# Four-layer language tower on one core: q and k projected in packed tiles, attention loads and stores of the first chunks reordered between two DMA queues

**Trace summary.** One profiled execution on the slowest core, in us unless ns is written; L12 is line 12 of the kernel. 1 busy time (PEld: TensorE's weight loads), 2 busy tenths in 40 slices (PEclk: granted clock), 3 DMA queues, 4 the chain that ended last, 5 costly groups with the idle time before them and its releaser, 6 DMA issues. The chain is left out here.

```text
span 3067.5 us, 37055 instructions
## 1 busy us (share of the span) xinstructions
PE 2536.7 (83%) x11736; PEld 1354.1 (44%) x11737; DVE 2154.8 (70%) x3002; ACT 1903.9 (62%) x2685; POOL 1603.9 (52%) x989
## 2 busy tenths in 40 slices
PE   6759999899998899959957874996699996549996
PEld 3423433333333343412234444995322221549995
DVE  2699999989998899737646535113777773577775
ACT  1399999999999999816723541442257772024442
POOL 2279999999999999900020110453101111117774
PEclk9889999999999999969977985997779997669997
DMA  3410000000000000141105203673411100228884
GB/s 107 141 34 0 1 0 0 11 0 1 0 0 11 1 0 1 41 85 49 39 11 106 65 24 108 170 177 91 124 46 49 47 19 2 90 84 231 228 229 139
DMA packets 118774, 196.58 MB, mean 64 GB/s; under 512 B 33522, under 2 KB 87984, under 8 KB 116528
## 3 DMA queue, kind: packets, MB, share of 16 engines
q1 hardware_dynamic: 93076, 161.34, 18.2%
q0 software_dynamic: 24320, 31.71, 4.8%
q10 hardware_dynamic: 1244, 1.87, 0.2%
HBM read 151.72 MB, written 44.50 MB: 64 GB/s over the span
## 5 line engine op out<-in xcount | busy, mean ns | idle before, releaser
L804 PE MATMUL mk_total<-mk_buf,ident 128*128 128x512 f32 x1824 | 809.0, 598 | 108.5 <-ACT mk_buf L671 79.8
L781 POOL TENSOR_TENSOR mk_buf<-mk_buf,mk_neg_max 128x2048 f32<-128x2048 f32 x134 | 608.2, 4565 | 0.0
L804 PEld LDWEIGHTS mk_total<-mk_buf,ident 128*128 128x128 f32 x1824 | 341.1, 190 | 571.5 <-issue 377.1
L720 DVE SCALAR_TENSOR_TENSOR mk_lowest<-mk_buf,tab,mk_lowest 128x1024 f32<-128x1024 f32 x418 | 537.8, 1287 | 48.8 <-ACT mk_buf L665 15.3
L1196 DVE TENSOR_REDUCE a_top<-a_slot 128x2 f32<-128x1024 f32 (+3 forms) x384 | 417.8, 1120 | 165.1 <-PE a_slot L1080 104.4
L1162 ACT ACTIVATE a_pt<-a_score 128x512 f32<-128x512 f32 (+3 forms) x768 | 371.2, 560 | 179.5 <-PE a_score L1101 109.8
L665 ACT ACTIVATE mk_buf<-keys,tab 128x1024 f32<-128x1024 f32 x382 | 449.9, 1228 | 18.6 <-PEq L439 18.6
L1080 PE MATMUL a_slot<-a_ks,a_qs 72*128 72x512 bf16 (+4 forms) x768 | 244.0, 395 | 78.5 <-DMA a_ks<-k_pieces 61.1
L675 ACT ACTIVATE mk_buf<-mk_buf,tab 128x1024 f32<-128x1024 f32 x268 | 291.6, 1135 | 19.3 <-POOL mk_buf L781 19.3
L1049 POOL CAST a_top_all<-a_top 128x16 bf16<-128x16 f32 x48 | 9.5, 198 | 538.4 <-PE a_score L1101 326.7
L1705 POOL DMA_INDIRECT m_sums<-m_e_y,m_put x120 | 190.5, 1587 | 115.9 <-ACT m_e_y L1848 78.3
(11 more groups left out here) (332 smaller groups left out, 3976.7 us busy)
## 6 DMA issues: line engine op xcount, KB each, us to landing
m_e_w<-in_moe_w SPq DMA_DIRECT2D x120, 579.0 KB, 4.3
a_ks<-k_pieces SPq DMA_DIRECT2D x144, 64.0 KB, 2.6
a_qs<-q_pieces SPq DMA_DIRECT2D x132, 64.0 KB, 2.5
q_pieces<-p_piece SPq DMA_DIRECT2D x72, 96.0 KB, 1.9
a_ks<-k_pieces SPq DMA_DIRECT2D x36, 192.0 KB
a_qs<-q_pieces SPq DMA_DIRECT2D x33, 192.0 KB
m_sums<-mk_scaled SPq DMA_DIRECT2D x16, 384.0 KB, 4.7
k_pieces<-p_piece SPq DMA_DIRECT2D x64, 96.0 KB, 1.9
```

Of the source, the lines that this page charges most:

```text
L720: nc.vector.scalar_tensor_tensor(out=out, in0=pair(q)[:, j % 2, :], scalar=column(2, q, j % 2), in1=lowest[:] if j else snap[:], op0=ALU.s ...
L781: nc.gpsimd.tensor_tensor(pair(q), pair(q), neg_max[:, (n - 1) % 2, :].unsqueeze(1).to_broadcast([P, 2, W]), ALU.subtract).then_inc(off_po ...
L804: mm = nc.tensor.matmul(total[n % 2][:, w:w + 512], k["ident"][:], pair(q)[:, u, w:w + 512], start=p == 0 and u == 0, stop=False)
```

**Old kernel.**

| what | value |
|---|---|
| median of 3 runs | 3069.03 us (3065.04 to 3070.14) |
| profiled execution | 3069.25 us, of which the span of the trace is 3067.5 us |
| PE busy | 2536.7 us (83%) |
| DVE busy | 2154.8 us (70%) |
| ACT busy | 1903.9 us (62%) |
| POOL busy | 1603.9 us (52%) |
| moved by DMA | 196.58 MB, 64 GB/s on average |

**Computes.**

```python
h = tok_mlp(tok_embed[x])                        # embedding 768 -> 192 -> 192
# block 0: attention whose keys are log-sum-exp mixtures over 192 components per key element
keys = logsumexp_e(log N(k_e | mean, std) + log_mix)
h = h + (softmax(q @ keys^T) / sqrt(192)) @ v @ Wproj + bproj         # q, k, v of layernorm(h), 12 heads of 16
# block 1: on layernorm(h): causal attention of 12 heads of 16, then 8 experts, top 2
h = h + ffn(layernorm(h))
# block 2: differential attention: 24 half heads of 8, pairs subtracted with lambda
h = h + diff_attention(layernorm(h))
# block 3: 16 experts, top 4, swiglu
h = h + moe(layernorm(h))
```

**Patch.** Four edits:

1. project_qkv packs channels into full tiles of 128 partitions. In the second and third call q and k together are 384 channels, three tiles per sequence: 12 items in place of 16. In the first call q of two sequences is three tiles: 6 items in place of 8; the third of them holds the last 64 channels of both sequences, in four matmuls of 64 columns of weights. Each piece is stored by one or two DMAs per copy, according to what the tile holds. The weights of q and k are one tensor, the biases too.
2. mixture_keys no longer loads h back; this load becomes the first of `ahead` in a0.
3. attend issues its first loads in another order. In a0 and a1 SP doesn't wait for DVE's fill; ACT issues q of chunk 0 and all of chunk 1; SP issues k of chunk 0 and chunk 2; chunk 3 comes at SP's step 12, behind the first rows of maxima. In a2 the order is chunk 0, 1, 2 on SP, and chunk 3 at step 12.
4. `ahead` is issued one DMA a step from step 16 (32 in a2) on, and the loads of chunk 4 and later are put into the first half of their steps: in a0 and a1 three a step over four steps, all ahead of the rows of maxima.

```diff
@@ project_qkv
-        items = [("q", c, b) for c in range(2) for b in range(B)]
         if keys is None:
-            items += [("k", c, b) for c in range(2) for b in range(B)]
+            items = [("qk", c, b) for b in range(B) for c in range(3)]
+        else:
+            items = [("q", c, b) for b in range(0, B, 2) for c in range(3)]
+        def rows_of(what, c, b):
+            if what == "qk":
+                ends = [[(0, P, q_pieces, 0, b)], [(0, 64, q_pieces, P, b), (64, P, k_pieces, 0, b)], [(0, P, k_pieces, 64, b)]]
+                return ends[c]
+            return [(0, P, q_pieces, 0, b + c)] if c < 2 else [(0, 64, q_pieces, P, b), (64, P, q_pieces, P, b + 1)]
-                    for i in range(copies[what]):
-                        sp.wait_ge((hi_ready, mid_ready, lo_ready)[i % 3], n + 1)
-                        first = i * hd + c * hd // 2
-                        sp.dma_start(out[b, first:first + hd // 2, :, :].rearrange("d c (h s) -> (d c h) s", s=S),
-                                     piece[i % 3][:, n % R, :]).then_inc(pieces_out[n % R], 16)
+                    for i in range(3):
+                        sp.wait_ge((hi_ready, mid_ready, lo_ready)[i], n + 1)
+                        for lo, hi, to, first, batch in rows_of(what, c, b):
+                            for copy in range(i, to.shape[1] // hd, 3):
+                                rows = to[batch, copy * hd:(copy + 1) * hd, :, :].rearrange("d c (h s) -> (d c h) s", s=S)
+                                sp.dma_start(rows[first:first + hi - lo, :], piece[i][lo:hi, n % R, :]).then_inc(pieces_out[n % R], 16)
+                        elif what == "qk":
+                            mm = nc.tensor.matmul(out[:], wqk[:, h, c * P:(c + 1) * P], xT[0:HC, h, b * S:(b + 1) * S],
+                                                  start=h == 0, stop=h == 1)
+                    if what == "q" and c == 2:
+                        for h in range(2):
+                            mm = nc.tensor.matmul(out[64:P, :], wqk[:, h, P:C], xT[0:HC, h, (b + 1) * S:(b + 2) * S],
+                                                  start=h == 0, stop=h == 1)
@@ mixture_keys
-                sp.dma_start(h_words, h_home).then_inc(returned, 16)
                 sp.wait_ge(stored, 48 * 4)
-                sp.wait_ge(returned, 32)
+                sp.wait_ge(returned, 16)
@@ attend, loads_at
-        return [(j, n) for n in range(count) if n * span // count == i] if R <= j < CHUNKS else []
+        return [(j, n) for n in range(count) if n * (span // 2) // count == i] if R <= j < CHUNKS else []
@@ attend, sync
-                for j in range(R):
-                    sp.wait_ge(filled, j + 1)
+                def first(j):
+                    if K0 > FILL:
+                        sp.wait_ge(filled, j + 1)
                     for dst, src in blocks(j):
                         sp.dma_start(dst, src).then_inc(loaded[j], 16)
-                for to, source in ahead:
-                    sp.dma_start(to, source).then_inc(ahead_in, 16)
+                first(0)
+                if K0 > FILL:
+                    first(1)
+                first(2)
                 for g in range(G):
+                    if g == SLOTS + 4:
+                        first(3)
+                    if 2 * SLOTS * subs <= g < 2 * SLOTS * subs + len(ahead):
+                        to, source = ahead[g - 2 * SLOTS * subs]
+                        sp.dma_start(to, source).then_inc(ahead_in, 16)
@@ attend, scalar
+                if K0 == FILL:
+                    row = 0
+                    for qp, kp, length in runs:
+                        act.dma_start(qs[row:row + length * hd, 1, :], q_pieces[0, qp * hd:(qp + length) * hd, 1, :])\
+                            .then_inc(loaded[1], 16)
+                        act.dma_start(ks[row:row + length * hd, 1, :], k_pieces[0, kp * hd:(kp + length) * hd, 1, :])\
+                            .then_inc(loaded[1], 16)
+                        row += length * hd
```

More of the change, by code:

```diff
@@ L413, in sb @@
             return cx.enter_context(nc.sbuf_tensor(tag + name, shape, dt))
-        wq, wk, wv, bq, bk, bkp, bv = (k["par"][x] for x in ("wq", "wk", "wv", "bq", "bk", "bkp", "bv"))
+        wqk, wv, bqk, bkp, bv = (k["par"][x] for x in ("wqk", "wv", "bqk", "bkp", "bv"))
         R = 4
-        x = sb("x", [HC, R, S])
-        rest = sb("rest", [HC, R, S])
-        piece = [sb(f"piece{i}", [HC, R, S], BF16) for i in range(3)]
+        x = sb("x", [P, R, S])
+        rest = sb("rest", [P, R, S])
+        piece = [sb(f"piece{i}", [P, R, S], BF16) for i in range(3)]
         slot = [cx.enter_context(nc.psum_tensor(f"{tag}slot{i}", [P, 512], F32)) for i in range(4)]
@@ L425, in project_qkv, with sends @@
         ones_set = sem(tag + "ones_set")
[L427 removed]
         if keys is None:
[L429 removed]
+            items = [("qk", c, b) for b in range(B) for c in range(3)]
+        else:
+            items = [("q", c, b) for b in range(0, B, 2) for c in range(3)]
         splits = list(items)
[L431 removed]
+        def rows_of(what, c, b):
[3 more added lines that the diff above has]
+            return [(0, P, q_pieces, 0, b + c)] if c < 2 else [(0, 64, q_pieces, P, b), (64, P, q_pieces, P, b + 1)]
+        def sends(n):
+            return sum(to.shape[1] // hd for _, _, to, _, _ in rows_of(*splits[n]))
         def sent(n):
[L435 removed]
+            return 16 * sum(sends(m) for m in range(n % R, n, R))
         if keys is not None:
@@ L461, in _ @@
                 for r in range(R):
-                    sp.wait_ge(pieces_out[r], sent(len(splits) + r))
+                    sp.wait_ge(pieces_out[r], 16 * sum(sends(m) for m in range(r, len(splits), R)))
             @block.gpsimd
@@ L548, in whole @@
                         act.wait_ge(rest_ready, n - R + 1)
-                    nc.scalar.activation(x[:, n % R, :], slot[n % 4][0:HC, :], ACT.Identity,
-                                         bias=(bq if what == "q" else bk)[:, c:c + 1]).then_inc(ring.free[n % 4], 1)
+                    column = c if what == "qk" else c // 2
+                    nc.scalar.activation(x[:, n % R, :], slot[n % 4][:], ACT.Identity, bias=bqk[:, column:column + 1])\
+                        .then_inc(ring.free[n % 4], 1)
                 whole(0)
@@ L2023, in projection @@
         def projection(p):
-            loads = [(par[to][:], p[name]) for to, name in (("wq", "Wq"), ("wk", "Wk"), ("wv", "Wv"), ("bq", "bq"), ("bk", "bk"))]
+            loads = [(par[to][:], p[name]) for to, name in (("wqk", "Wqk"), ("wv", "Wv"), ("bqk", "bqk"))]
             return loads + [(par["bv"][:], p["bv"].partition_broadcast(P))]
@@ L2055, in mixture_keyed_attention @@
                        sum_factor=float(np.sqrt(np.float32(C))),
-                       ahead=output(d["mix"]) + projection(d["ffn"]) + affine(d["ffn"]["ln1_w"], d["ffn"]["ln1_b"]))
+                       ahead=[(h[:].rearrange("p t c -> p (t c)"), h_home)] + output(d["mix"]) + projection(d["ffn"]) + affine(d["ffn"]["ln1_w"], d["ffn"]["ln1_b"]))
                 project_out(nc, k, sem, "o0_", yT, h, h)
@@ L2136 @@
     bias = a["L0_attn_bqkv"].reshape(C, 3)
-    for i, n in enumerate("qkv"):
-        arrays[f"mix.W{n}"] = halves(w[:, :, i] if n == "v" else w[:, rows12, i])
+    arrays["mix.Wqk"] = halves(np.concatenate([w[:, rows12, 0], w[:, rows12, 1]], axis=1))
+    arrays["mix.Wv"] = halves(w[:, :, 2])
     bq, bk = bias[rows12, 0], bias[rows12, 1]
-    arrays["mix.bq"] = bq.reshape(2, HC).T
-    arrays["mix.bk"] = bk.reshape(2, HC).T
+    arrays["mix.bqk"] = np.stack([bq[0:P], np.concatenate([bq[P:C], bq[P:C]]), np.zeros(P, bq.dtype)], axis=1)
     arrays["mix.bk_packed"] = np.stack([bk[0:P], np.concatenate([bk[P:C], bk[P:C]])], axis=1)
@@ L2149 @@
     for g, p in (("ffn", "L0_ffn_"), ("diff", "L1_attn_")):
-        for i, n in enumerate("qkv"):
-            if g == "ffn":
-                wn, bn = a[p + "attn_qkv_w"][:, i * C:(i + 1) * C], a[p + "attn_qkv_b"][i * C:(i + 1) * C]
-            else:
-                wn, bn = a[p + "W" + n], a[p + "b" + n]
-            if n != "v":
-                rows = rows12 if g == "ffn" else rows24
-                wn, bn = wn[:, rows], bn[rows]
-            arrays[f"{g}.W{n}"] = halves(wn)
-            arrays[f"{g}.b{n}"] = bn if n == "v" else bn.reshape(2, HC).T
+        if g == "ffn":
+            wn = [a[p + "attn_qkv_w"][:, i * C:(i + 1) * C] for i in range(3)]
+            bn = [a[p + "attn_qkv_b"][i * C:(i + 1) * C] for i in range(3)]
+        else:
+            wn, bn = [a[p + "W" + n] for n in "qkv"], [a[p + "b" + n] for n in "qkv"]
+        rows = rows12 if g == "ffn" else rows24
+        arrays[f"{g}.Wqk"] = halves(np.concatenate([wn[0][:, rows], wn[1][:, rows]], axis=1))
+        arrays[f"{g}.bqk"] = np.concatenate([bn[0][rows], bn[1][rows]]).reshape(3, P).T
+        arrays[f"{g}.Wv"], arrays[f"{g}.bv"] = halves(wn[2]), bn[2]
```

19 lines of the change are left out of this document (9 added, 10 removed).

**Forecast.** No engine could give much in the mixture keys' loop; gains lay around it. Gains of 16.9 + 4.6 + 6.0 + 7.5 + 0.5 = 35.5 us, less 5.7 in cycles, took 3069.25 to 3039.5 us; range 3021 to 3057.

**Outcome.** The kernel now needs 0.77% less time.

Four runs of the changed kernel have a median of 3045.69 us (3041.48 to 3047.01), four of the kernel before 3068.53 us: a ratio of 0.9923, 95% interval 0.9911 to 0.9935, which is 23.6 us less (19.9 to 27.3). The forecast was 3039.5 with a range from 3021 to 3057. The sign and the range held; the changed kernel is 6 us slower than its own forecast, and the stages show that this 6 is the sum of larger errors with both signs.

What follows compares the result with a forecast made beforehand.

Steps and rivals of the forecast that it cites:

- the start of a0 and a1: First scores of a0 and a1: first rows of maxima no longer wait behind loads, 6.0 and 7.5 us less.
- the end of the mixture keys: Between the last stores of keys and a0: without the load of h, 4.6 us less.
- the backlog (B): Cycles of a0 and a1: twelve loads in a row make rows land late, 1.1 us a cycle; 3059 us, chance 0.14.
- the ring: Cycles of a0 and a1: sums, twelve loads, rows' way to PE, scores until next sums; 13.2 us in a0, 13.0 in a1.
- "The rows are not late" (C): Cycles of a0 and a1: 18.5 us of keys' waits go and nothing replaces them; 3015 us, chance 0.18.
- The clock (D): Cycles of a0 and a1: new waits bring PE to 1.2 GHz for 60% of each; 3085 us, chance 0.06.
- E: Projections: packed halves run one after the other and 128-row stores bind SP, so packing brings nothing; 3056 us, chance 0.08.
- the 16.9 of the sum: Three projections: packing q and k saves 3.3 + 6.9 + 6.7 = 16.9 us.
- In the second projection it is 4 stores an item, 1.9 us against 1.74: within the ring's lead, nothing: Second projection: SP's stores at 1.9 us an item against PE's 1.74 cost nothing of the 6.9 us gain.
- the 1.8 us of lateness in the third: Third projection: DVE gets the slots of items 7 and 11 about 1.8 us late in all, leaving 6.7 of 8.5.
- Chunk 1's lateness: Start of a0: chunk 1 shares the engines with chunk 2, up to 1 us of DVE's wait; a1: 1.7 us taken off.
- the rule of the Trainium skill in the prediction: Loads of a0 and a1: a second issuing engine saves only issuing, as all transfers share 16 DMA engines; split gives nothing.

Runs made afterwards that it cites:

- six slots: The changed kernel with six slots for pieces in the projections in place of four: 3037.91 us, ratio 0.9909 to the kernel before.
- chunk 1 on both queues: The changed kernel with chunk 1 of a0 and a1 shared: q on ACT's queue, keys on SP's ahead of chunk 2; 3043.57 us, ratio 0.9917 to the kernel before.

**Why the prediction was right, and where it was not.**

**The sign and the range** held because the terms at the start of a0 and a1 and at the end of the mixture keys rest on rows of this kernel, and because it counted what would be late next. That the profile's −27.8 comes near the forecast's −29.8 is in part luck: the projections gave 11.1 us less than forecast and the starts 3.3 less, and most of that came back from the loop of the mixture keys, the cycles of a0, a2 and stages that no term held. Of the rivals, the backlog (B) falls: the DMA share in the cycles was 0.20, rows were on PE 2.8 us after their issue, and it took more issues, not more bytes, to lengthen the ring. "The rows are not late" (C) falls for twelve loads and is what happens with seven. The clock (D) did not fall from the first scores to the last products: 0.93 in a0 and 0.90 in a1, where it had been 0.91 and 0.90. The packing brought 6.1 us (2.8 to 9.2), so E, that it brings nothing, falls too; but this is nearer to E than to the 16.9 of the sum, and E had named the stores, though those of 128 rows.

**The step that failed** is "In the second projection it is 4 stores an item, 1.9 us against 1.74: within the ring's lead, nothing", and with it the 1.8 us of lateness in the third. I priced all stores at the 0.49 us of 96-row ones. Those of 128 rows did take that. But the packed middle tile needs stores of 64 rows, 24 of 48, and they took 0.64 each: 6.8 us of SP for a sequence of three items, 2.3 an item. That gave 0.5 us where 6.9 stood, and 2.6 where 6.7 stood. Deeper slots gave 4.5 of it back in the second projection and 1.8 in the third, and more stores of 64 rows took 12.9 and 21.9 away, so the mechanism is shown from both sides. Part of the loss was not the wait itself but the lower clock after it, which my sum did not hold.

**The end of the mixture keys**: the term was 4.6 and the gap shrank by 4.8. The loop itself was 1.6 us shorter in the profiled run. That can't be put down to the edit: with the load of h gone, the profiled loops took 1198.3 us in four kernels, 1199.7 and 1199.8 in two and 1201.5 to 1201.6 in four, where it was 1200.0. PE was at the lower clock for 50 to 51 us, 58 us and 64 to 65 us of them in these three groups.

**The starts of a0 and a1**: 4.3 and 5.9 in place of 6.0 and 7.5. Chunk 1's lateness was seen and put at up to 1 us, and it was 2.46 and 4.17. The row of the landing at 4.8 us was taken with one queue issuing; with two the loads of chunks 1 and 2 landed 5.5 to 11.4 us after their issue, in the median 7.8 to 9.3 by group. The two queues issued the three chunks in 8 us where it had been 16, and the last of them landed 19.4 us after the block's begin, where it had been 20.0. So the engines moved the bytes hardly sooner, as the rule of the Trainium skill in the prediction says. What the split did change is who came first: the last keys of chunk 1 landed 19.4 us after the begin, together with those of chunk 2, where they had landed after 13.7.

**The cycles**: the ring was forecast at 13.2 us and took 13.15 in the cycle shown. The rest of a1 became 4.0 us longer, with 3.1 forecast. In a0 it was 0.8 shorter, with 2.6 longer forecast. Six of its eight cycles became 6.4 us longer, with 6.7 in the sum. The two in which PE also broadcasts the divisions took 17.3 and 19.3 us before and 14.3 and 15.9 after, 6.4 less, where the sum took only the 4.1 of waits for keys away. The rest goes with the clock, of which the sum held nothing. The longer of the two, before and after:

```profile
1474.67:1493.97 19.30, 17.24 (x71) 4.36 (x72) 10.95 (x11) 9.28 (x18) 0.84 (x4) 0.73 0.16 49
```
```profile
1462.94:1478.84 15.90, 14.44 (x73) 4.09 (x71) 11.24 (x11) 9.55 (x18) 0.84 (x4) 0.89 0.20 52
```

**What was left of the error**: the stages that the forecast has a term for gave −23.1 us in the profiles, all others −4.7, together −27.8; by the ratio it is −23.6. a2 was 4 us shorter, with 0.5 forecast: 1.2 up to its first scores and 2.8 behind them. Behind them its waits were the same to 0.1 us, and PE's busy time went from 298.2 to 295.3 us. The windows of this part, the kernel before first, then the changed one, then the one with six slots:

```profile
2237.61:2568.22 330.61, 298.21 (x1622) 88.24 (x1622) 227.78 (x206) 226.90 (x431) 39.82 (x120) 0.94 0.12 32
```
```profile
2215.40:2543.22 327.82, 295.34 (x1623) 87.48 (x1621) 228.67 (x207) 226.71 (x431) 39.77 (x120) 0.95 0.15 36
```
```profile
2209.65:2535.05 325.40, 293.02 (x1623) 87.54 (x1621) 228.80 (x207) 226.69 (x431) 39.66 (x121) 0.96 0.15 36
```

In all thirteen profiles this part takes one of three lengths, 325.4 to 325.7, 327.7 to 328.1 or 330.4 to 330.6 us, and the trace has PE at the lower clock for 28 to 29, 34 to 35 or 40 to 41 us of it. The change's loads are found with each of the three (330.4 with chunk 1 on both queues). So these 2.8 us, and the 1.6 of the mixture keys' loop, belong to how the clock was granted in the profiled runs, and not to the change. What decides which of the three a run gets is open.

**What to carry to other kernels.**

When a small DMA on the critical path shares its queue with large ones, count the issues between it and its predecessor before reordering them: the order chose which wait PE had, and the number of DMAs decided how long it was. Laying pieces out so that neighbours load together took twelve to seven and was worth more than the whole change, also without it. Loads issued on two queues at once share the engines, so what is needed first has to be issued first across both. A stage's gain of 2 or 3 us in one profile can be the granted clock alone; compare the stage in several profiles before giving it to an edit. A packing that splits a tile between two destinations pays in stores; price them by their own shape, and give the ring more lead: here two more slots removed its waits.

**What the runs showed of the hardware that I had not expected.**

What SP takes for one DMA does not follow its bytes. Loads of 16, 32 and 48 rows (64, 128 and 192 KB) stood 0.45 to 0.46 us apart, which is why merging paid in full. Loads of 8 and 16 rows in turn stood 0.35 apart, stores of 96 rows 0.49, of 128 rows 0.49 to 0.50, and stores of 64 rows 0.64, in the projections as in the mixture keys (six in 3.91 us). The smallest ones are dear too: DMAs of sums, 2 KB, stood 0.63 us apart, and the three rows of maxima, 12 KB, 0.82. Why stores of 64 rows are dearer than those of 128 is not settled by any run here.

A pause of PE costs more than itself: after 4.61 us of waiting, 48 products of v took 10.65 us in the changed kernel, the first of them at the lower of the two clocks, and after 1.0 us of waiting they took 8.07, in the kernel before and with six slots alike. The stage lost 3.6 us by the wait and 2.6 by the clock.
